# Score pieces for the row maxima regrouped over PSUM banks, and the maxima transposed in one step

### What does this kernel compute?

```python
# HIDDEN = 512, N_HEADS = 32, N_KV = 8, HEAD_DIM = 16, Q_PER_KV = 4, 64-wide causal blocks
x = x + 0.5 * ffn(layernorm(x)); x = x + attn(layernorm(x)); x = x + 0.5 * ffn(layernorm(x))
# attn
q, k = rope(q), rope(k)
scores = jnp.einsum('bqhd,bkhd->bhqk', q, k) * SM_SCALE
scores = jnp.where(mask[None, None], scores, jnp.finfo(scores.dtype).min)   # causal at this length
probs = jax.nn.softmax(scores, axis=-1)
ctx = jnp.einsum('bhqk,bkhd->bqhd', probs, v).reshape(B, S, HIDDEN)
```

### Which lines change?

The full blocks to the left of the diagonal of query tiles 6, 5 and 4 become single pieces, and every piece with a diagonal block becomes a pair piece. There are still 13 pairs and 12 singles with the same column counts; which slot holds which piece is worked out from the column counts. The maxima of a group are laid out as 64 columns (part, half, head, tile), transposed in one matmul to 64 rows of 128, and copied and moved from there.

```diff
 def score_pieces():
     double, single = [], []
-    for qt in (7, 6, 5, 4):
-        double += [("pair", [(qt, qt, j, 0, 512)]) for j in (0, 1)]
-    double += [("pair", [(6, 10, j, 512, 384)]) for j in (0, 1)]
-    double += [("pair", [(2, 2, j, 0, 384)]) for j in (0, 1)]
-    for b in (0, 1):
-        single += [(b, [(7, 11, j, 512, 512)]) for j in (0, 1)]
-    for b in (0, 1):
-        single += [(b, [(5, 9, j, 512, 256) for j in (0, 1)])]
-    for b in (0, 1):
-        single += [(b, [(3, 3, j, 0, 512)]) for j in (0, 1)]
-    for b in (0, 1):
-        single += [(b, [(0, 0, 0, 0, 128), (0, 0, 1, 0, 128), (4, 8, 0, 512, 128), (4, 8, 1, 512, 128)])]
+    for qt, k0, w in ((7, 512, 512), (6, 512, 384), (3, 0, 512), (2, 0, 384)):
+        double += [("pair", [(qt, qt + 4 if k0 else qt, j, k0, w)]) for j in (0, 1)]
+    double += [("pair", [(5, 9, j, 512, 256) for j in (0, 1)])]
+    double += [("pair", [(qt, slot, j, k0, 128) for qt, slot, k0 in ((0, 0, 0), (4, 8, 512)) for j in (0, 1)])]
     double += [("pair", [(1, 1, j, 0, 256) for j in (0, 1)])]
+    double += [("pair", [(7, 7, j, 0, 512)]) for j in (0, 1)]
+    for qt in (6, 5, 4):
+        for b in (0, 1):
+            single += [(b, [(qt, qt, j, 0, 512)]) for j in (0, 1)]
...
-    nm = at("nm", [P, SEQ_TILES, 2, 2, 2], F16, K0 + 2816)
+    nm = at("nm", [P, 2, 2, 2, SEQ_TILES], F16, K0 + 2816)
...
-    mrow = at("mrow", [8, SEQ], F16, C0 + 6144)
+    mrow = at("mrow", [8 * SEQ_TILES, P], F16, C0 + 6144)
...
-                sp.dma_start(qa[g % BUF][at_row:at_row + 1, :, :], mrow[4 * i + 2 * b:4 * i + 2 * b + 2, :])\
+                sp.dma_start(qa[g % BUF][at_row:at_row + 1, :, :].rearrange("r j (t q) -> r (j t) q", q=P),
+                             mrow[2 * SEQ_TILES * n:2 * SEQ_TILES * (n + 1), :])\
                     .then_inc(m_placed, 16)
...
-            nc.scalar.copy(mrow[:, :], wide(("rowmax", g, 0))[0:8, 0, :].bitcast(F16)).then_inc(wide_taken, 1)
+            nc.scalar.copy(mrow[:, :], wide(("rowmax", g, 0))[0:8 * SEQ_TILES, 0, :].bitcast(F16)[:, 0:P]).then_inc(wide_taken, 1)
...
             pe.wait_ge(nm_ready, g + 1)
             wide_free(("rowmax", g, 0))
-            bank = wide(("rowmax", g, 0))[0:8, 0, :].bitcast(F16)
-            for qt in range(SEQ_TILES):
-                last = tr(bank[:, qt * P:(qt + 1) * P], nm[:, qt, :, :, :].rearrange("p i b j -> p (i b j)"),
-                          ident16[:, :])
-            last.then_inc(mt_full, 1)
+            bank = wide(("rowmax", g, 0))[0:8 * SEQ_TILES, 0, :].bitcast(F16)
+            tr(bank[:, 0:P], nm[:, :, :, :, :].rearrange("p i b j t -> p (i b j t)"), ident16[:, :])\
+                .then_inc(mt_full, 1)
```

More of the change, by code:

```diff
@@ L1115, in reduce_piece @@
                     dst = rowmax[:, slot, :, j]
-                else:
-                    dst, src = rowmax[:, slot, :, :], src.rearrange("p b (j w) -> p b j w", w=w)
+                elif len(parts) == 2:
+                    dst, src = rowmax[:, slot, :, :], src.rearrange("p b (j w) -> p b j w", w=w)
+                else:
+                    dst = rowmax[:, slot:parts[2][1] + 1:parts[2][1] - slot, :, :].rearrange("p s b j -> p b s j")
+                    src = src.rearrange("p b (s j w) -> p b s j w", s=2, w=w)
                 nc.vector.tensor_reduce(dst, src, AX.X, ALU.max).then_inc(pair_taken, 1)
@@ L1121, in reduce_piece @@
             _, slot, j, _, w = parts[0]
[L1122 to L1133, removed]
+            nc.vector.tensor_reduce(rowmax[:, slot, kind, j:j + 1], ps[:, SINGLE_BANK, 0:w], AX.X, ALU.max)\
+                .then_inc(single_taken, 1)
         def split_rowmax(k):
@@ L1145, in split_rowmax @@
                 dve.wait_ge(mt_full, k)
-            top = rowmax[:, 0:SEQ_TILES, :, :].rearrange("p t b j -> p t (b j)")
-            hi, lo = (nm[:, :, i, :, :].rearrange("p t b j -> p t (b j)") for i in range(2))
+            top = rowmax[:, 0:SEQ_TILES, :, :].rearrange("p t b j -> p (b j) t")
+            hi, lo = (nm[:, i, :, :, :].rearrange("p b j t -> p (b j) t") for i in range(2))
             nc.vector.tensor_scalar(hi, top, -1.0 / M_UNIT, None, ALU.mult).then_inc(max_step, 1)
```

### What did one profiled run look like?

One profiled execution on the slowest core, in us unless ns is written; L12 is line 12 of the kernel. 1 busy time (PEld: TensorE's weight loads), 2 busy tenths in 40 slices (PEclk: granted clock), 3 DMA queues, 4 the chain that ended last, 5 costly groups with the idle time before them and its releaser, 6 DMA issues.

```text
span 1675.7 us, 25169 instructions
## 1 busy us (share of the span) xinstructions
PE 1503.1 (90%) x9664; PEld 686.4 (41%) x9664; DVE 883.8 (53%) x1387; ACT 642.1 (38%) x887; POOL 151.7 (9%) x217
## 2 busy tenths in 40 slices
PE   1788998999999768888888888888999999999998
PEld 0233444444445433333333333333444444444443
DVE  7888513413454878777777777761441241422212
ACT  4564111212221332777777777765121211212111
POOL 0320000000001340111111111111000000000000
PEclk9989999999999985999999999999999999999999
DMA  9403600000000000000000000005100000000000
GB/s 388 166 0 109 278 0 1 1 0 0 1 1 1 1 20 13 2 2 2 2 2 2 2 2 2 2 13 209 44 1 0 0 26 0 26 1 0 26 0 25
DMA packets 14667, 57.37 MB, mean 34 GB/s; under 512 B 2928, under 2 KB 2928, under 8 KB 14064
## 3 DMA queue, kind: packets, MB, share of 16 engines
q1 hardware_dynamic: 14576, 56.10, 8.6%
HBM read 40.63 MB, written 15.20 MB: 33 GB/s over the span
## 4 chain that ended last, share of the span: by engine, by line
PE 73%; DVE 15%; ACT 8%; issue 4%; DMA 0%; POOL 0%; DVEq 0%; ACTq 0%; POOLq 0%
PE ps L1217 31%; PE ps L1238 15%; PE ps L1465 8%; PE ps L1386 5%; DVE rowmax L1118 4%; PE ps L1520 3%; PE ps L1448 3%; PE ps L1264 2%; ACT probs L727 2%; PE ps L1473 1%; PE ps L1211 1%; DVE w_all L883 1%; PE ps L1348 1%; PE ps L1390 1%; ACT ka L695 1%
## 5 line engine op out<-in xcount | busy, mean ns | idle before, releaser
L727 ACT ACTIVATE probs<-ps 128x1024 f32<-128x1024 f32 (+3 forms) x384 | 293.3, 810 | 76.0 <-PE ps L1448 73.8
L1217 PE MATMUL ps<-xt_hi,w_all 128*128 128x512 f16 x896 | 284.0, 389 | 41.6 <-DVE w_all L883 19.4
L1118 DVE TENSOR_REDUCE rowmax<-ps 128x2 f32<-128x1024 f32 (+2 forms) x208 | 236.6, 1138 | 54.3 <-PE ps L1386 46.9
L1386 PE MATMUL ps<-ka,qa 48*128 48x512 f16 (+3 forms) x768 | 172.6, 345 | 32.0 <-DVE rowmax L1118 17.8
L971 DVE SCALAR_TENSOR_TENSOR hb<-ps,scal,silub 128x512 f32<-128x512 f32 x56 | 42.0, 751 | 266.5 <-PE ps L1217 266.5
L1448 PE MATMUL ps<-qa,ka 50*128 50x512 f16 (+3 forms) x768 | 145.2, 335 | 34.7 <-ACT ka L695 13.2
L1217 PE MATMUL ps<-xt_lo,w_all 128*128 128x512 f16 x448 | 174.5, 389 | 0.0
L1465 PE MATMUL ps<-probs,vs 128*32 128x512 f32 (+3 forms) x1536 | 168.1, 511 | 2.9 <-ACT ctx_sb L742 2.9
L1217 PEld LDWEIGHTS ps<-xt_hi,w_all 128*128 128x128 f16 (+1 forms) x896 | 89.5, 100 | 155.8 <-issue 40.9
L1133 DVE TENSOR_REDUCE rowmax<-ps 128x1 f32<-128x512 f32 (+1 forms) x192 | 132.1, 688 | 36.0 <-PE ps L1394 34.8
L1238 PE MATMUL ps<-w32b_all,hhib 128*128 (+1 forms) x448 | 133.2, 379 | 0.0
(11 more groups left out here) (148 smaller groups left out, 2219.3 us busy)
## 6 DMA issues: line engine op xcount, KB each, us to landing
spill<-w_all SPq DMA_DIRECT2D x1, 10752.0 KB, 28.8
w32b_all<-spill SPq DMA_DIRECT2D x1, 7168.0 KB, 19.7
x<-x_in SPq DMA_DIRECT2D x4, 1024.0 KB, 5.3
y_out<-x SPq DMA_DIRECT2D x4, 1024.0 KB, 4.2
wbase<-m1t SPq DMA_DIRECT2D x4, 896.0 KB, 12.7
w_raw<-w1t SPq DMA_DIRECT2D x4, 896.0 KB, 14.2
wbase<-m3t SPq DMA_DIRECT2D x4, 896.0 KB, 24.3
w_raw<-w3t SPq DMA_DIRECT2D x4, 896.0 KB, 24.3
```

Of the source, the lines that this page charges most:

```text
L727: nc.scalar.activation(probs[u % PBUF][:, 2 * pair:2 * pair + 2, 0:q1 - q0], wide(("scores", (g, u), pair))[:, :, 0:q1 - q0], ACT.Exp, sca ...
L1118: nc.vector.tensor_reduce(dst, src, AX.X, ALU.max).then_inc(pair_taken, 1)
L1217: last = mm(ps[:, bank, :], w[a][:, k, bass.ts(t, P)], xt[b][:, k, :], start=(k == 0 and n == 0), stop=(k == HB - 1 and n == 2))
L1386: return mm(ps[:, bank, off:off + w], qa[v][64 * b:64 * b + ROWS, j, qt * P:(qt + 1) * P], ka[v][64 * b:64 * b + ROWS, k0:k0 + w], start=T ...
```

### How fast was the old version?

| what | before |
|---|---|
| time, median of 3 runs | 1675.8 us (1675.35 to 1676.09) |
| the profiled execution, its span | 1677.46 us, 1675.7 us |
| PE, DVE, ACT busy, share of the span | 90%, 53%, 38% |
| one step of the attention (from 812.27 to 843.74 us, its first reduction to the next one's) | 31.47 us |
| reduction of a pair piece of 1024, of 768 columns (650 to 1100 us) | 1220 ns, 953 ns |
| reduction of a single piece of 512 columns | 688 ns |
| exponential over 512, over 256 columns | 600 ns, 384 ns |
| idle of DVE before 1024-column pair reductions, 650 to 1100 us | 44.0 us in 115 |

### What did the forecast say?

TensorE's ordered queue was taken to set the attention's pace. Per step 0.55 + 0.6 - 0.4 = 0.75 us, 12 us in all, gave 1675.8 - 12 = 1664 us; predicted was 1663 us, between 1648 and 1674 us.

### Faster or slower?

Change in run time: +0.55%.

The changed kernel took 1685.95 us (median of 5 runs, 1683.3 to 1687.4) where the kernel before took 1676.09 us (median of 5 runs beside it). The ratio is 1.0055, 95% interval 1.004 to 1.007: slower by about 10 us.

A forecast was written before the change was run, and what follows sets the result against it.

The forecast's parts named there:

- VectorE's work stays the same: In each attention step, VectorE keeps nine reductions of 1024, four of 768 and twelve of 512 columns; no time counted.
- The transposition gives 0.55 us a step: Row maxima: one transpose and a 128-column copy replace eight and a full-width copy; 1.1 us saved per step, half counted.
- The smaller pieces of the DMA: DMA to the extra rows: its scores come some 4 us after it ends, so nothing was counted.
- The masks side by side give 0.6 us a step: TensorE's masks on pair halves run side by side: 10 x 0.09 = 0.9 us per step, partly hidden, 0.6 counted.
- The new wait in slot 6 costs 0.4 us a step: Single behind a context's transposes: TensorE waits until VectorE has normalised, 0.59 us of idle, 0.4 us counted as loss.
- The way to the other side: VectorE absorbs both gains while the new wait is paid in full: 10 us more, 1685 us; chance of slower 0.08.

### Why was the prediction wrong?

The kernel was forecast at 1663 us (1648 to 1674), faster with a chance of 0.86; it took 1685.95 us, 9.9 us more than before.

**The main cause.** The change also moved the four pair pieces of 768 columns from slots 7 to 9 of each step to slots 1 to 5, because the new list of pieces is written in another order, and the number of pieces in each slot, which is worked out from the sizes, moved with them. From the second pair of slots 7 to 9 on VectorE reduces pieces almost without a gap and TensorE waits for it, so there each reduction counts in full, 1.23 us with 1024 columns against 0.96 us with 768. Early in the step the small pairs save less (0.70 of the 1.08 us by which they are shorter), since VectorE idles there for TensorE anyway.

The lengths of a steady step (one of those between the first and the last of the attention in which the clock stayed up) show it one change at a time. The transposition by itself took it from 31.47 to 30.87 us. The new pieces, with their sizes in the old order and so the old slots, made it 31.02 us. The new order of sizes with the slots held made it 31.54 us, and the new slots 31.73 us. In whole times, from the medians: -8.05 us (1676.09 to 1668.04 us, the transposition), +2.05 us (to 1670.09 us, what the pieces hold, the masks among it) and +15.86 us (to 1685.95 us, the order of sizes with its slots) make 9.86 us. The other way round it is the same picture: the old pieces with the one-step transposition rose from 1668.04 to 1681.29 us when only their pairs were put in the new order of sizes (and the slots that follow from it), and what the pieces hold then adds 4.66 us. These runs were not all made side by side: the kernel before took 1676.01 us beside one set of them and 1676.72 us beside the other, so each term is good to some 0.7 us. Not all of the 15.86 us is the stretch in slots 7 to 9: of the 14.3 us between the two profiled executions 9.2 us are the steady steps, 2.2 us a longer first step, which came in all four kernels with the new slots, 1.6 us the last step and 1.2 us a fall of the clock.

Point by point:

- *VectorE's work stays the same.* This was the step that failed. The forecast had the same nine reductions of 1024, four of 768 and twelve of 512 columns before and after, and put VectorE at nothing for it. Their sum is indeed the same (883.8 and 883.9 us), but their order and their slots were not, and these cost 0.71 us a steady step (31.02 to 31.73 us), nearly all of the 0.75 us that the whole change was to give. A reduction costs what the place where it stands makes it cost, and the places of the long and short ones were exchanged. The difference of one pair, 1220 - 953 ns for 256 columns in the profile before, is 1.04 ns a column. The Trainium skill ("VectorE: DVE Perf Modes", the perf-mode tier table) has `tensor_reduce` at 1x from any memory. The trace agrees in that no size is reduced at a faster rate: 688, 953 and 1220 ns for 512, 768 and 1024 columns, 1.04 ns for each column more.
- *The transposition gives 0.55 us a step.* Right: alone it gave 0.60 us a step and 8.0 us in all. The parts were 0.24 us for the transpose and 0.26 us for the copy, near the 0.2 and 0.28 us that were assumed, and halving for VectorE was about right. The smaller pieces of the DMA cost nothing that this run shows.
- *The masks side by side give 0.6 us a step.* This term had the wrong sign, the second miss. The work did go: TensorE's busy time per steady step is 27.17 us with the transposition alone and 26.30 us with the new pieces at the old order of sizes, 0.87 us less, where 0.9 was forecast. But the step got longer, 31.02 us against 30.87 us, 2 us in all. The waits moved with the masks. Without them VectorE's idle time before singles fell, by 0.77 us at most in the four places where it is listed (before the single that had held four masked blocks from 0.84 to 0.48 us). But a single is filled while VectorE reduces a pair for 1.22 us, and a pair while it reduces a single for only 0.68 us, and its idle time before pairs rose by 0.61 us (0.26 us of it before the pair of tiles 0 and 4 with its four masked blocks, 0.18 us before the pair of tile 5 with its two) and before the two contexts by 0.12 us. The pieces also changed places among equal sizes, so which mask caused which wait is not shown one by one. On the halves side by side the Trainium skill ("TensorEngine Tiling (Array Packing)", Key Properties) says that tiles of the array work independently; the trace agrees, two halves of a mask took 0.06 us of the chain as one did.
- *The new wait in slot 6 costs 0.4 us a step.* The wait is there, 0.65 us of TensorE's idle time. How much of it reaches the end depends on the rest: with the new pieces put in the old slots, which removes it, the steady step fell by only 0.19 us, and the kernel took 1688.4 us, no less, with four steps in which the clock fell; with the old pieces put in the new slots the kernel went from 1676.0 to 1688.4 us. The second figure holds the whole move of slots and not the wait alone, which was not tried by itself.
- *Not foreseen: the clock.* In the kernel before, TensorE has its full granted clock in every steady step. In the changed one it fell to 0.81 and 0.76 (a mean of the two levels, 2.4 and 1.2 GHz) in two stretches of 4 us in the middle of one step, and that step took 1.22 us more than its neighbours; before it fell TensorE had been busy for 3.35 and 3.04 us of two stretches of 4 us, but the same two values stand at the same place of the step before it, where nothing fell. Longer steps with a lower clock came also with the pieces alone (three, of 1.3 to 1.4 us more each), with the new pieces in the old slots (four, 1.3 to 1.5 us each) and with the old pieces in the new slots (one, 1.3 us). The Trainium skill ("TensorE: Matmul & The Clock Gate", Part 1) says that the clock depends on how busy the engine has been; the traces agree in so far as the three kernels with the most idle time of TensorE in a steady step (5.31 to 5.54 us) had one, three and four such steps, and the kernel before, with 3.91 us, had none. But the old pieces in the new slots had one with 4.59 us, and the new pieces with the old order of sizes none with 4.72 us, so the idle time of a step alone does not tell. What exactly brings it about stays open.
- *The way to the other side.* The strongest way to a slower kernel was named, with 1685 us, as both gains absorbed by VectorE and the wait paid in full. The time came out so, but not by that mechanism: the transposition's gain was not absorbed (only the masks' was), the new wait was not paid in full where it could be told apart, and the order of sizes was not named. A chance of 0.08 was too little for a kernel in which the two engines wait for each other so often.

### What carries over to other kernels?

When two engines alternate, the same total of work is not the same time: before a list of pieces is rewritten, note which pieces stand in the stretch where the second engine has no gap, and keep the short ones there. Look where TensorE's work goes, not only how much of it goes: here 0.87 us less of it in a step, with the masks moved to the pieces that are filled behind VectorE's short reductions, made the step 0.15 us longer. And where slots are computed from sizes, print them before and after: a reorder that looks harmless moves everything behind it, so a good change (here the transposition, 8 us by itself) should be timed alone before it is joined to another.

### What did the runs show of the hardware that was not expected?

TensorE's granted clock can fall for some microseconds in the middle of a stage in which it works all the time with short waits: in the changed kernel one step at a mean clock of 0.95 took 32.95 us where its neighbours took 31.73 and 31.72 us, and TensorE's busy time in it was 27.75 us where theirs was 26.4 us. In the kernel with the new pieces in the old slots this came in four steps of the profiled execution, with the pieces alone in three and with the old pieces in the new slots in one; in the kernel before, with the transposition alone and in the two kernels whose pairs were reordered in none. One execution of each was profiled, but in the kernel with four such steps all four executions have a mean clock of 0.962 to 0.964, below every execution of the others (0.966 to 0.972), which fits such steps in each of them.
